# One reduction in place of two adds in the second pass of a graph layer

## The diff under test

The two adds that sum the three products `ev[..., 0]`, `ev[..., 1]` and `ev[..., 2]` become one `tensor_reduce` over a view of `ev` with the three products innermost. It reads 384 elements per partition and writes 128 to a new tile `evs`, which the last product reads. VectorE's instructions of a duo go from seven to six, and its signals from five to four.

```diff
-        ev = sb("ev", [P, 2, 2, 3, MUL])
+        ev, evs = sb("ev", [P, 2, 2, 3, MUL]), sb("evs", [P, 2, 2, MUL])
...
                     wait(dve, ev_ready, n)
-                    nc.vector.tensor_tensor(ev[:, par, :, 0, :], ev[:, par, :, 0, :], ev[:, par, :, 1, :], ALU.add).then_inc(ev2_ready.sem, 1)
+                    nc.vector.tensor_reduce(out=evs[:, par], in_=ev[:, par].rearrange("p t d u -> p t u d"), op=ALU.add, axis=AX).then_inc(evs_ready.sem, 1)
                     nc.vector.tensor_tensor(m_[:, :, 1:4, 1, :], evd, wd[:, :, MUL:P].unsqueeze(2).to_broadcast([P, 2, 3, MUL]), ALU.mult)
-                    wait(dve, ev2_ready, n)
-                    nc.vector.tensor_tensor(ev[:, par, :, 0, :], ev[:, par, :, 0, :], ev[:, par, :, 2, :], ALU.add).then_inc(ev3_ready.sem, 1)
                     wait(dve, te_ready, n)
                     nc.vector.tensor_tensor(m_[:, :, 1:4, 0, :], mix[:, :, 8:9, :].to_broadcast([P, 2, 3, MUL]), shd, ALU.mult)
-                    wait(dve, ev3_ready, n)
-                    nc.vector.tensor_tensor(m_[:, :, 0, 1, :], wd[:, :, 3 * MUL:D], ev[:, par, :, 0, :], ALU.mult).then_inc(msg_ready.sem, 1)
+                    wait(dve, evs_ready, n)
+                    nc.vector.tensor_tensor(m_[:, :, 0, 1, :], wd[:, :, 3 * MUL:D], evs[:, par], ALU.mult).then_inc(msg_ready.sem, 1)
```

More of the change, by code:

```diff
@@ L1001, in stage_sums @@
         apart, eq_ready = s("apart"), s("eq_ready")
-        ev_ready, te_ready, ev2_ready, ev3_ready = s("ev_ready"), s("te_ready"), s("ev2_ready"), s("ev3_ready")
+        ev_ready, te_ready, evs_ready = s("ev_ready"), s("te_ready"), s("evs_ready")
         msg_ready = s("msg_ready")
@@ L1105, in _ @@
             def _(dve):
-                for x in (ev_ready, te_ready, ev2_ready, ev3_ready, msg_ready):
+                for x in (ev_ready, te_ready, evs_ready, msg_ready):
                     x.credit(dve)
```

## The computation

```python
es = ys[dst]                                   # rows gathered for the edges
ev = yv[dst]                                   # [edges, 64, 3]
m0a = wA * es * sh0
m0b = wD * jnp.einsum('eud,ed->eu', ev, sh1) * INV_SQRT3
m1a = wB[:, :, None] * es[:, :, None] * sh1[:, None, :]
m1b = wC[:, :, None] * ev * sh0[:, :, None]
...
ns = jax.ops.segment_sum(mid_s, src, num_segments=N)
nv = jax.ops.segment_sum(mid_v, src, num_segments=N)
```

## Where the time went without the edit

| what | value |
|---|---|
| median of 3 runs | 3348.11 us |
| the profiled execution's own time | 3362.06 us |
| its span | 3360.3 us |
| TensorE matmul busy | 2827.7 us (84%) |
| VectorE busy | 2227.0 us (66%) |
| GpSimd busy | 2059.3 us (61%) |
| ScalarE busy | 1830.2 us (54%) |
| the second pass's gathers, first to last start | 1434.2 to 2589.4 us |

### One profiled run, no edit

One profiled execution on the slowest core, in us unless ns is written; L12 is line 12 of the kernel. 1 busy time (PEld: TensorE's weight loads), 2 busy tenths in 40 slices (PEclk: granted clock), 3 DMA queues, 4 the chain that ended last, 5 costly groups with the idle time before them and its releaser, 6 DMA issues. The chain is left out here.

```text
span 3360.3 us, 57862 instructions
## 1 busy us (share of the span) xinstructions
PE 2827.7 (84%) x11626; PEld 1651.5 (49%) x11627; DVE 2227.0 (66%) x6386; ACT 1830.2 (54%) x4317; POOL 2059.3 (61%) x1957
## 2 busy tenths in 40 slices
PE   0888799989999899778888988889887854999997
PEld 0776465555656555533333333333332854566564
DVE  3999566666666566478888988889887774223222
ACT  6444455555555555467777777777776232222322
POOL 4443577777777777677777777777775125222222
PEclk9999799989889899989999999999999655999998
DMA  7444233333333333355655666666667242211310
GB/s 185 149 153 156 89 123 119 121 122 121 123 120 122 121 119 120 106 185 181 193 189 188 202 195 196 193 187 197 200 193 139 68 142 94 74 60 60 105 60 9
DMA packets 239407, 460.31 MB, mean 137 GB/s; under 512 B 54390, under 2 KB 153994, under 8 KB 239096
## 3 DMA queue, kind: packets, MB, share of 16 engines
q0 software_dynamic: 88240, 239.90, 22.1%
q1 hardware_dynamic: 149510, 218.82, 20.4%
q10 hardware_dynamic: 1600, 0.92, 0.1%
HBM read 291.03 MB, written 175.17 MB: 139 GB/s over the span
## 5 line engine op out<-in xcount | busy, mean ns | idle before, releaser
L1041 POOL DMA_INDIRECT s_y<-ytab,s_w x832 | 895.1, 1076 | 266.2 <-issue 233.3
L1164 PE MATMUL s_pO<-s_msg,s_eq 128*128 128x512 f32 x1664 | 908.6, 628 | 162.9 <-DVE s_msg L1135 127.7
L784 POOL DMA_INDIRECT rec<-e_rec,e_place x784 | 803.2, 1024 | 264.4 <-issue 210.5
L1086 ACT COPY sums<-s_pO x832 | 482.8, 580 | 304.3 <-PE s_pO L1164 294.7
L1164 PEld LDWEIGHTS s_pO<-s_msg,s_eq 128*128 128x128 f32 x1664 | 292.9, 193 | 572.8 <-issue 559.6
L1125 DVE TENSOR_TENSOR s_ev<-s_y,s_w 128x384 f32<-128x384 f32 x416 | 229.4, 551 | 177.2 <-DMA s_y<-ytab,s_w 161.5
L1160 PE MATMUL s_pO<-s_zero_b 128*128 128x512 bf16 x832 | 320.7, 385 | 0.0
L941 PE MATMUL e_pW<-e_fc,e_h 64*128 64x256 f32 x1568 | 311.5, 478 | 1.3 <-issue 1.1
L1067 ACT ACTIVATE s_eq<-iota,s_w 128x128 f32<-128x128 f32 x832 | 288.1, 396 | 11.0 <-DMA s_w<-rec 10.9
L873 DVE TENSOR_SCALAR e_rec<-e_pW,e_shb 128x128 f32<-128x128 f32 x392 | 136.0, 347 | 238.4 <-PE e_pW L941 238.1
L2082 PE MATMUL x_pH<-x_xT,x_w 128*128 128x489 f32 (+1 forms) x512 | 223.7, 597 | 19.3 <-ACT x_hid L1986 18.4
(11 more groups left out here) (310 smaller groups left out, 5023.7 us busy)
## 6 DMA issues: line engine op xcount, KB each, us to landing
s_w<-rec SPq DMA_DIRECT2D x208, 528.0 KB, 3.7
s_y<-ytab,s_w POOLq DMA_INDIRECT x832
rec<-n_zer SPq DMA_DIRECT2D x99, 132.0 KB, 1.7
rec<-e_rec,e_place POOLq DMA_INDIRECT x784
buf<-e_zeros SPq DMA_DIRECT2D x48, 172.0 KB
x_w<-in_L_ffn_w SPq DMA_DIRECT2D x16, 512.0 KB, 5.1
x_w<-in_L_ffn_w SPq DMA_DIRECT2D x8, 1024.0 KB, 7.3
x_xb<-buf SPq DMA_DIRECT2D x8, 952.0 KB
```

Source lines behind the costliest of these rows:

```text
L784: pool.indirect_dma_start(k.rec, bass.IndirectOffsetOnAxis(ap=place[:, j, g:g + 1], axis=0), rec[:, j, g, :], None).then_inc(sent[j].sem, 16)
L1041: pool.indirect_dma_start(y[:, s_, :], None, k.ytab, bass.IndirectOffsetOnAxis(ap=w[:, c_, q, D + 1:D + 2].bitcast(I32), axis=0)).then_inc ...
L1086: nc.scalar.copy(k.sums[:, bass.ds(to, CNT)], pO[:, bass.ds(at, CNT)]).then_inc(kept.sem, 1)
L1164: nc.tensor.matmul(pO[:, bass.ds(at[q], CNT)], eq[:, m % 4, g % 2, :], msg[:, m % 4, g % 2, 0:8, :].rearrange("p a c -> p (a c)"), start=F ...
```

## Forecast, written ahead of the run

The prediction took GpSimd's gathers to set the second pass's 1161.3 us, with VectorE's added 0.07 us per pair of tiles off the path. Shorter gather waits were to save 8 us (6 to 12), giving 3340 us, range 3328 to 3352.

## Timing with the edit

The kernel now needs 3.7% more time.

The changed kernel takes 3467.15 us (median of 4 runs, 3454.14 to 3474.76); the kernel before takes 3346.09 us beside it. The ratio is 1.0371 (95% interval 1.0346 to 1.0397): slower by 121 us, where 3340 us was forecast.

What follows compares the result with a forecast made beforehand.

Steps and rivals of the forecast that it cites:

- The second pass runs at GpSimd's pace: Second pass: 832 gathers, 895.1 us busy plus 266.2 us idle, make the whole 1161.3 us; VectorE has slack.
- a fixed gap: Between gathers in the second pass: almost all of the 266.2 us idle was taken as fixed issue gap.
- a step of 0.47 us: VectorE, per pair of tiles: reduction priced like a 384-element product, replacing two 0.20 us steps; 2.42 us, under GpSimd's 2.79.
- An instruction of one input holds no gather off: VectorE beside gathers: only two-input instructions delay a gather, so the two adds drop out of the wait.
- A gather waits for the rest of the instruction in which it begins: Gathers beginning inside a VectorE step wait it out, less 0.06 us; dropping two adds saves 6 to 12 us, 8 taken.
- Its check there: Kernel before: computed mean gather wait of 0.115 us, for random starts, against the measured 1.076 - 0.95 = 0.126 us.
- The strongest way to the slow side: Second pass: the longer reduction holds gathers off too, 19 us more, 3367 us; any slower result was given 0.16.

## Looking back

### Why the prediction was wrong

The main cause, shown from both sides: the reduction, VectorE's only instruction of one input, among instructions of two inputs. In such a chain a gather that begins while VectorE works without a pause is often passed over at one boundary after another, until VectorE pauses or comes to the reduction. With the reduction replaced by an add of two inputs over the same 384 elements, in the same place, the kernel took 3369.75 us and one gather lasted over 1.8 us. With only the first add of the kernel before turned into a short reduction of one input, it took 3478.51 us and 104 gathers lasted that long. In the changed kernel there are 120, in the kernel before 12, and their waits grew from 30.9 to 132.9 us: 102 of the 108 us that the gathers gained, in a pass that takes as long as its gathers. All five kernels with a reduction have 98 to 120 long gathers, the three without one 1 to 12. That it is the single input, and nothing else about a reduction, is not shown, since no other instruction of one input was tried.

- *The second pass runs at GpSimd's pace, and VectorE's own time is off the path.* Right in the main. The gathers' idle time is not all a fixed gap: 28.1 us of it before, and 4.5 after, ended with a product of VectorE. But the gathers gained 108.0 us of busy time, the time from the first to the last start grew by 106.0 us and the median by 121 us.
- *The reduction takes a step of 0.47 us, and a duo on VectorE goes from 2.35 to 2.42 us.* Nearly right: the step is about 0.50 us (a reduction started at 1507.89 us, the product behind it at 1508.40), and a duo takes 2.45 us from one reduction to the next (1507.89 to 1510.34). It stays under the pace of the gathers. Yet this length turns up again: a passed-over gather of 2.13 us and the 0.30 us to the next one come to one duo, so GpSimd falls into step with VectorE and brings one gather where a duo needs two, until VectorE runs dry.
- *An instruction of one input holds no gather off.* Right. The 121 gathers that began inside a reduction have a mean length of 0.95 us, the length of one that begins with VectorE idle. The Trainium skill ("SBUF — State Buffer", section "Who interferes with whom") says of a `tensor_reduce` on trn2 that it never contends with GpSimd; the trace agrees.
- *A gather waits for the rest of the instruction in which it begins and for nothing after it, so that two adds out of the chain are 6 to 12 us saved.* This is the step that failed. It fitted the kernel before, because there a gather nearly always gets in at the next boundary: of the 506 that began in duos without a pause in front of them, 487 waited at most for the rest of that instruction and 19 did not. Its check there, a mean wait of 0.115 us for 0.126 measured, came so close partly by luck: 30.9 of the 104.7 us of waiting lie in 12 gathers for which the rule has no place. It was carried over to a chain in which it does not hold. In the changed kernel 165 gathers began in the long product in front of the last one in such duos, and 162 of them were passed over at its end; 92 began there in a duo that followed a pause, and all 92 were let in. The same page of the Trainium skill ("SBUF: two separate sides") says that whichever starts first gets the shared ports for the whole instruction and the other blocks. By the traces the second half holds, but a gather that waits is not always the next to be served: one that began 0.24 us into that product took 2.13 us and let three instructions go ahead that began after it.
- *The strongest way to the slow side is that the reduction also holds gathers off, at 3367 us.* The side was right, the way was not: the reduction holds nothing off, and the loss was 121 us where that way was priced at 19.

Two other explanations fell. The waits that went with the second add are not the cause: put back on the changed kernel they left it at 3449.42 us (3450.25 with one of the two), and taken out of the kernel before they left that at 3347.8 us. Nor is the number of waits on VectorE: two more, long met, gave 3471.78 us.

What stays open is why a boundary between two instructions of two inputs lets a gather in, in a chain without a one-input instruction or in the changed kernel's first duo after a pause, and shuts it out in later duos behind a reduction. VectorE's steps in a duo of the changed kernel are the same to 0.01 us in both, and no run here looks inside that hand-over. A few ns can decide, too: in the kernel before, in duos without a pause, 103 gathers began up to 0.01 us ahead of a long product; 86 took under 1 us, and 17 were shut out, 11 of them for over 1.8 us. With the short reduction nearly all gathers near such a start began just behind it, so part of that kernel's loss may be such a shift; gathers that began in the middle of the product in front of the last one were passed over there (84 of 85) where the kernel before let them in (70 of 70).

### What to carry to other kernels

Where GpSimd's gathers set the pace beside a busy VectorE, look at how long single gathers take and which VectorE instruction each begins and ends in; the mean of a group hides that some wait for a whole row of instructions. An instruction that holds nothing off can still change who gets in afterwards, so a sum over single instructions is not enough: a change of VectorE's operations there is worth an early run. And a change that is off the path by its own time (0.1 us of a duo here) can act through the engine that does set the path.

### What the hardware showed that was not expected

- A waiting gather can be overtaken by VectorE instructions that begin later: by ten in the kernel before, where one gather took 4.59 us and not 0.95, and by five with the short reduction (3.04 us). In the changed kernel 120 gathers waited 0.94 to 1.2 us.
- All 12 long waits of the kernel before, 1.3 to 5.3 us in a chain of two-input instructions alone, belong to gathers that began within 0.01 us of the start of a long product, and end as VectorE pauses.
- Where a reduction ends such waits, they end about 0.05 us ahead of its start; where a pause does, about 0.13 us ahead of the end of the last instruction before it. That holds for a reduction over 384 elements and for one over 128.
- Two inputs in place of one, over as many elements, made the kernel faster: 3369.75 us against 3467.15 us, though that kernel leaves out the sum of the three products.
